# One last stage for selection and output, one transfer for the router weights, expert biases slot by slot, and one semaphore moved out

## The chip, the core and the metric

The kernel runs on one core of one Trainium2 chip. Its engines are TensorE (PE, with PEld for the loading of its weights), VectorE (DVE), ScalarE (ACT), GpSimd (POOL) and SyncE (SP), which here only issues transfers. Each has a program of its own, and they meet at semaphores. The metric is the device time of one execution in microseconds, median of several runs.

## The reference

Four layers of a vision network, each a convolution part and a feed-forward part, with a residual each. The input is x of 4 images, 64 channels, 48 x 48 tokens. Of its parts these matter here:

```python
def _L0_ffn_ref(x, gate_w, gate_b, W1, b1, W2, b2):      # layers 0, 1 and 2 alike, 8 experts
    probs = jax.nn.softmax(xf @ gate_w + gate_b, axis=-1)
    top2_vals, top2_idx = jax.lax.top_k(probs, 2)
    cw = jnp.zeros((N, Ee)).at[jnp.arange(N)[:, None], top2_idx].add(top2_vals)
    def step(acc, params):
        w1, bb1, w2, bb2, we = params
        h = jax.nn.gelu(xf @ w1 + bb1, approximate=False)
        y = h @ w2 + bb2
        return (acc + we[:, None] * y, None)
...
def _L3_ffn_ref(x, attention_mask, wr, br, w1, b1, w2, b2):
    weights = (jnp.einsum('bsd,do->bso', x, wr) + br)[..., 0]      # router weight of each token
    k = max(1, int(0.5 * s)); kk = k - 1
    _, idx = jax.lax.top_k(weights, k)
    sel_idx = idx[:, :kk]                                          # the kk tokens of highest weight
    ...
    y = y * w_sel[..., None]
    processed = jnp.zeros_like(x).at[batch_idx, sel_idx].set(y)
    return processed + x
...
x = x + _L0_conv_ref(_ln_c(x), ...)
t = _to_tokens(x)
t = t + _L0_ffn_ref(_ln_t(t), ...)          # and so on for layers 1, 2 and 3
```

## The kernel before

The tokens X stay in SBUF for the whole kernel as 128 partitions x 72 slots x 64 channels. A partition is a block of 12 x 6 tokens (BY x BX) of one image, 32 partitions an image; a slot is a token of the block; a row is six slots. The work goes in stages, one behind the other: load, l0c (attention of layer 0), l0f (its mixture of experts), l1a, l1w and l1o (layer 1's attention), then an enclosing stage "late" with l2 (in it l1f, the mixture of layer 1 that also prepares the sampling points of layer 2, and l2f) and l3 (l3a, l3f with l3g, and l3s, the selection), and at last the store. A stage (class Stage, lines 39 to 52) has its own memory and semaphores. On leaving it all engines meet at the end of its block (L49); if it owns semaphores, they are cleared and all engines meet once more (L51, L52). An enclosing stage has such an exit too, after that of the last stage in it. Nothing of the next stage starts earlier.

mixture_ffn works in 9 chunks of 8 slots (CH = 8, NCH = 9). For a chunk, TensorE turns the tokens (L1186), computes the gate's logits (L1192), and for each of 2 halves x 8 experts the hidden layer (`up`, L1224 and L1225, two 128x512 matmuls in a reduced fp32 format that add up to full precision). ScalarE applies gelu (L1315). Then, slot by slot, `down(i, k)` multiplies by the second weights: eight 128x64 fp32 matmuls (L1238) into one of two PSUM tiles. VectorE scales each slot's eight results by the experts' weights (`weigh`, L1065), adds them up (L1091), and at the chunk's end adds the sum to X (L1103). It computes the experts' weights as well (L1036 to L1059), for the next chunk, between the slots. The order on TensorE is written out in `chunk(i, ...)`: down(i, k), some `up` of the next half or chunk, turns at k = 1, logits from k = 3. `down(i, k)` waits until VectorE has scaled slot k - 2.

The bias of the second layer, the sum over experts of weight times b2, enters in two ways. In l0f and l1f once a chunk: at k = 4 TensorE turns the chunk's weights (`turn_weights`, L1245), ScalarE copies them (L1311), at k = 6 TensorE multiplies them with a block matrix of the biases (`biases`, L1249, 64 x 512, loaded by eight DMAs at L932), and VectorE adds the product to X ahead of weigh(7) (L1088). In l2f once a slot: ahead of the eight expert matmuls one matmul (L1233) of `two_rows` (a 128x128 tile that is one in two rows) with `b2_parts` (the high and the low part of all biases, 512 wide) fills the PSUM tile with the biases, and the experts add to it; scaling then weights biases and products together. VectorE makes the two parts at the stage's start (L84, L1123, L1125).

The selection l3s finds, for each image, the weight above which 1151 tokens lie. SyncE writes the router weights w (128 x 72) into a table in HBM in image order, with one DMA for each line of blocks (L2555, 16 of them), and loads them back as all 2304 weights of an image in each of its partitions (L2560). VectorE meanwhile adds the residual (L2573), then searches, with one TensorE matmul a round (L2567) for the sum over partitions. At its end it computes `sel`, the weight of a chosen token or zero (L2622 to L2627), scales the branch y with it (L2628) and adds it to X (L2630). Then the store: TensorE turns X row by row (L211, 24 matmuls a row, 288 in all), ScalarE copies each row to its place in an image (L220), and when all twelve are there SyncE stores four images (L228).

## Time and profile before

| | |
|---|---|
| median of 3 runs | 3577.25 us (3576.28 to 3582.61) |
| the profiled execution | 3577.41 us, span 3575.6 us |
| busy share of the span | PE 67%, DVE 68%, POOL 47%, ACT 23% |
| mean granted TensorE clock | 0.760 of full speed |
| l0f, from its first turned weights to its last addition | 394.83 to 618.04 us |
| l1f, the same | 1256.81 to 1492.03 us |
| l3s, from the first router DMA to the last addition | 3462.70 to 3549.06 us |
| store, to the end of the span | 3550.43 to 3575.6 us |

Times in the rows are microseconds from the start of the span. A timeline row is one group of like instructions on an engine: its start, its time, engine, line of the kernel, operation, output and inputs with their shapes, and how many; in brackets how long the engine had been idle before it and what ended that. SPq is SyncE's queue, where an issue's time is not the transfer's. Matmuls overlap, so their starts say more than their ends. Granted clocks of 0.50 and 1.00 are 1.2 and 2.4 GHz.

### The profile page before, as it was taken

What the parts mean: (1) busy time and instruction counts of PE and PEld (TensorE: products, weight loads), DVE (VectorE), ACT (ScalarE), POOL (GpSimd) and SP (SyncE); (2) the same over time, 40 slices, a digit from 0 to 9 for tenths busy, and PEclk for the clock granted to TensorE, in tenths of its full rate; (3) what the DMA queues carried; (4) which work ended last, traced back from release to release, by engine and by line L of the source; (5) the groups of instructions that cost most, each with busy time, mean ns of one, the idle gap of its engine ahead of it and who ended that gap; (6) DMA issues with size and microseconds to landing.
All of it is one profiled execution on the core that took longest, in us unless ns stands there. A gap on an engine that the chain in (4) does not pass through costs nothing. (4 is left out here: it accounts for less than half of the span.)

```text
span 3575.6 us, 35376 instructions
## 1 busy us (share of the span) xinstructions
PE 2394.2 (67%) x13288; PEld 1853.1 (52%) x13288; DVE 2415.5 (68%) x3186; ACT 816.9 (23%) x1354; POOL 1690.4 (47%) x1494
## 2 busy tenths in 40 slices
PE   2887898697777799745677777776724555444541
PEld 2777787595333689622455444555523444433431
DVE  5992788456999399665566666665656666665665
ACT  1341454203332255300111111112201111111100
POOL 2000000204999001077677777751077777777720
PEclk7995899598999799867788888887855555555555
DMA  1000000011000101133233433331043333333311
GB/s 30 1 1 1 10 1 7 2 25 27 1 0 0 47 14 41 54 104 104 77 110 110 118 106 105 110 90 39 4 119 102 102 102 101 101 102 102 101 46 27
DMA packets 128444, 209.82 MB, mean 59 GB/s; under 512 B 46306, under 2 KB 84858, under 8 KB 127527
## 3 DMA queue, kind: packets, MB, share of 16 engines
q0 software_dynamic: 62208, 169.95, 16.4%
q1 hardware_dynamic: 66087, 37.88, 4.2%
q8 instruction: 94, 1.54, 0.2%
q14 instruction: 55, 0.45, 0.0%
HBM read 179.09 MB, written 26.28 MB: 57 GB/s over the span
## 5 line engine op out<-in xcount | busy, mean ns | idle before, releaser
L2083 POOL DMA_INDIRECT l3g_rows<-l_table,l_index x648 | 627.9, 969 | 196.8 <-issue 195.9
L2083 POOL DMA_INDIRECT l2f_rows<-l_table,l_index x648 | 621.4, 959 | 207.3 <-issue 192.3
L2135 PE MATMUL l2f_ps_sampled<-l2f_rows,ident 128*128 128x512 f32 (+1 forms) x1152 | 416.8, 522 | 187.6 <-DVEq L2147 149.6
L2135 PEld LDWEIGHTS l2f_ps_sampled<-l2f_rows,ident 128*128 128x128 f32 x1152 | 215.5, 223 | 393.0 <-issue 198.9
L1813 POOL TENSOR_TENSOR l1w_point<-l1w_hat_x,l1w_hat_a 128x1296 f32<-128x1296 f32 x100 | 291.8, 2954 | 189.3 <-ACT l1w_hat_x L1772 174.6
L2103 DVE TENSOR_TENSOR l2f_rows<-l2f_rows,l2f_ps_near_weight 128x2304 f32<-128x2304 f32 x72 | 183.8, 2553 | 239.3 <-DMA l2f_rows<-l_table,l_index 237.2
L2109 DVE TENSOR_REDUCE l3g_sampled<-l3g_rows 128x576 f32<-128x2304 f32 x72 | 293.4, 4075 | 2.5
L1856 PE MATMUL l1w_ps_acc<-l1w_part,ident 128*128 128x384 f32 x600 | 232.0, 531 | 90.9 <-DVE l1w_part L1833 87.2
L2405 PE MATMUL l3g_ps_out<-l_taps_w,l3g_sampled_t 128*128 128x64 f32 (+1 forms) x720 | 184.3, 428 | 61.2 <-ACT l3g_sampled_t L2443 61.2
L2397 PE MATMUL l3g_ps_turn<-ident,l3g_sampled 128*128 128x128 f32 (+1 forms) x360 | 94.1, 426 | 192.8 <-DVE l3g_sampled L2109 192.8
L1856 PEld LDWEIGHTS l1w_ps_acc<-l1w_part,ident 128*128 128x128 f32 x600 | 113.4, 201 | 209.2 <-DVE l1w_part L1833 142.9
L2405 PEld LDWEIGHTS l3g_ps_out<-l_taps_w,l3g_sampled_t 128*128 128x128 f32 (+1 forms) x720 | 162.5, 321 | 101.9 <-ACT l3g_sampled_t L2443 81.4
L2103 DVE TENSOR_TENSOR l3g_rows<-l3g_rows,l3g_ps_near_weight 128x2304 f32<-128x2304 f32 x72 | 183.2, 2544 | 46.9 <-DMA l3g_rows<-l_table,l_index 46.4
L1315 ACT ACTIVATE l2f_hidden<-l2f_ps_hidden,l2f_b_t 128x512 f32<-128x512 f32 x144 | 93.5, 685 | 365.5 <-PE l2f_ps_hidden L1225 365.4
L2397 PEld LDWEIGHTS l3g_ps_turn<-ident,l3g_sampled 128*128 128x128 f32 (+1 forms) x360 | 63.5, 210 | 204.0 <-DVE l3g_sampled L2109 157.3
L1844 DVE TENSOR_REDUCE l1w_ps_share<-l1w_point 128x144 f32<-128x1296 f32 x100 | 150.3, 1503 | 5.1 <-POOL l1w_point L1813 5.0
L2410 PE MATMUL l3g_ps_turn<-ident,l3g_parts 128*128 128x128 f32 x72 | 17.7, 428 | 201.4 <-DVE l3g_parts L2503 201.4
L1235 PEld LDWEIGHTS l2f_ps_expert<-l2f_w,l2f_hidden 128*128 128x128 f32 x1152 | 144.8, 197 | 3.7
L1238 PE MATMUL l0f_ps_expert<-l0f_w,l0f_hidden 128*128 128x64 f32 x1152 | 139.7, 276 | 8.8 <-DVE l0f_scaled L1065 7.3
L1238 PEld LDWEIGHTS l1f_ps_expert<-l1f_w,l1f_hidden 128*128 128x128 f32 x1152 | 138.7, 192 | 12.1 <-DVE l1f_scaled L1065 6.0
L1238 PEld LDWEIGHTS l0f_ps_expert<-l0f_w,l0f_hidden 128*128 128x128 f32 x1152 | 135.7, 193 | 14.0 <-DVE l0f_scaled L1065 10.2
L1235 PE MATMUL l2f_ps_expert<-l2f_w,l2f_hidden 128*128 128x64 f32 x1152 | 140.6, 277 | 0.0
(523 smaller groups left out, 5045.9 us busy)
## 6 DMA issues: line engine op xcount, KB each, us to landing
l2f_rows<-l_table,l_index POOLq DMA_INDIRECT x648, 2.8
l3g_rows<-l_table,l_index POOLq DMA_INDIRECT x648
l_table<-l_xp SPq DMA_DIRECT2D x24, 320.0 KB
l_table<-late_xn SPq DMA_DIRECT2D x24, 320.0 KB
l_table<-l1f_next_zeros SPq DMA_DIRECT2D x4, 648.0 KB
load_x_channels<-in_x SPq DMA_DIRECT2D x4, 576.0 KB
v_image<-l_v_halo SPq DMA_DIRECT2D x16, 144.0 KB
out<-store_out_channels SPq DMA_DIRECT2D x4, 576.0 KB
```

The costliest lines, as they stand in the source:

```text
L1235: mm = pe.matmul(ps_y[k % 2][:, e], hidden[:, e, k * P:(k + 1) * P], w2[:, e], start=False, stop=(e == E_N - 1))
L1238: mm = pe.matmul(ps_y[k % 2][:, e], hidden[:, e, k * P:(k + 1) * P], w2[:, e], start=True, stop=True)
L1315: act.activation(hidden[:, e, half * BANK:(half + 1) * BANK], ps_h[e % NH_BUF][:], ACT.Gelu, bias=b1_t[:, e:e + 1])\
L1813: pool.tensor_tensor(point[n % 2][:], hat_x[e][:], hat_a[(q * N + d) % 2][:], ALU.mult).then_inc(s["point"], 1)
L1844: dve.tensor_reduce(share[:, n % 2 * QS * HEADS:(n % 2 + 1) * QS * HEADS], point[n % 2][:].rearrange("p s (h k) -> p (s h) k", k=K2), AX, ...
L1856: mm = pe.matmul(acc[:, i, 0:BX * C], ident[:], part[n % 2][:, i * BX * C:(i + 1) * BX * C], start=(m == 0), stop=(m == NSTEP - 1))
L2083: pool.indirect_dma_start(out=self.rows[s % NBUF][:, k], out_offset=None, in_=self.table, in_offset=bass.IndirectOffsetOnAxis(ap=self.inde ...
L2103: dve.tensor_tensor(rows, rows, w.unsqueeze(2).to_broadcast([P, K2 * CORNERS, C]), ALU.mult).then_inc(self.weighed, 1)
L2109: return dve.tensor_reduce(self.sampled[n % 2][:], self.rows[n][:].rearrange("p k (r c) -> p k c r", c=C), AX, ALU.add)\
L2135: mm = pe.matmul(out, self.ident[:], self.gather.rows[n][:, points, q * C:(q + 1) * C], start=(q == 0), stop=(q == CORNERS - 1))
L2397: mm = pe.transpose(ps_t[k % 2][0:cols.stop - cols.start, m * P:(m + 1) * P], v[:, cols], ident[:])
L2405: mm = pe.matmul(ps_o[k % 2][:, 0:C], vt[k % 2][rows, m], taps_w[rows, m], start=(m == 0), stop=(m == NPAIR - 1))
```

## The change

It has four parts. First, select and store_tokens become select_and_store, one stage: scaling and adding go row by row (twelve rows, 128x384 each), the scaling of the next row written ahead of the addition of this one; TensorE waits for each row's addition, not for all of X; the store's stage is gone. Second, the table of the router weights keeps the order of partitions and slots, so that one DMA writes it, and the constant place_row is permuted to match. Third, l0f and l1f take the biases slot by slot, as l2f does, and turn_weights, biases, copy_weights and the addition of the bias are gone. Fourth, the semaphore table_written of stage l2 is now made in the enclosing stage "late", so that stage l2 owns none.

```diff
@@ mixture_ffn, sync @@
-            if sampling:
-                sp.wait_ge(s["zero"], 2)
-                for r in (0, LOW_ROW):
-                    sp.dma_start(b2[r:r + 1], w("b2").rearrange("e c -> (e c)").unsqueeze(0)).then_inc(s["b2"], 16)
-            else:
-                sp.wait_ge(s["zero"], 1)
-                for k in range(CH):
-                    sp.dma_start(b2_block[k * E_N:(k + 1) * E_N, k * C:(k + 1) * C], w("b2")).then_inc(s["b2"], 16)
+            sp.wait_ge(s["zero"], 2)
+            for r in (0, LOW_ROW):
+                sp.dma_start(b2[r:r + 1], w("b2").rearrange("e c -> (e c)").unsqueeze(0)).then_inc(s["b2"], 16)
@@ vector @@
-                    if k == CH - 1 and not sampling:
-                        x = X[:, i * CH:(i + 1) * CH, :]
-                        dve.wait_ge(s["bias"], i + 1)
-                        dve.tensor_tensor(x, x, ps_bias.rearrange("p (k c) -> p k c", c=C), ALU.add).then_inc(s["bias_added"], 1)
                     weigh(k)
...
-            if sampling:
-                dve.wait_ge(s["b2"], 16 * 2)
...
+            dve.wait_ge(s["b2"], 16 * 2)
+            high = whole[:, 0:E_N * C]
+            split(high_part(dve, high, b2[:]))
+            split(dve.tensor_copy(b2_parts[:].bitcast(F32R), high))
+            low = slice(LOW_ROW, LOW_ROW + 1)
+            split(dve.tensor_tensor(b2_parts[low].bitcast(F32R), b2[low], high[low], ALU.subtract))
@@ tensor @@
-                if sampling:
-                    pe.matmul(ps_y[k % 2][:].rearrange("p e c -> p (e c)"), two_rows[:].bitcast(F32R), b2_parts[:].bitcast(F32R), start=True, stop=False)
...
-                else:
-                    for e in range(E_N):
-                        mm = pe.matmul(ps_y[k % 2][:, e], hidden[:, e, k * P:(k + 1) * P], w2[:, e], start=True, stop=True)
+                pe.matmul(ps_y[k % 2][:].rearrange("p e c -> p (e c)"), two_rows[:].bitcast(F32R), b2_parts[:].bitcast(F32R), start=True, stop=False)
+                for e in range(E_N):
+                    mm = pe.matmul(ps_y[k % 2][:, e], hidden[:, e, k * P:(k + 1) * P], w2[:, e], start=False, stop=(e == E_N - 1))
...
-                    if not sampling and k == 4:
-                        turn_weights(i, last_chunk)
-                    if not sampling and k == 6:
-                        biases(i)
@@ select_and_store @@
-            for b in range(B):
-                for Y in range(NY):
-                    p = (b * NY + Y) * NX
-                    sp.dma_start(w_dram[b, Y * BY:(Y + 1) * BY].rearrange("i (X j) -> X i j", j=BX),
-                                 w[p:p + NX].rearrange("p (i j) -> p i j", j=BX)).then_inc(s["w_stored"], 16)
-            sp.wait_ge(s["w_stored"], 16 * B * NY)
+            sp.dma_start(w_dram, w).then_inc(s["w_stored"], 16)
+            sp.wait_ge(s["w_stored"], 16)
...
+            for i in range(BY):
+                pe.wait_ge(s["row"], i + 1)
+                if i >= 2:
+                    pe.wait_ge(s["copied"], i - 1)
...
-            link(dve.tensor_tensor(y, y, sel[:].unsqueeze(2).to_broadcast([P, S, C]), ALU.mult))
             dve.wait_ge(s["base"], 1)
-            link(dve.tensor_tensor(X[:, 0:S], X[:, 0:S], y, ALU.add))
...
+            scale_row(0)
+            for i in range(BY):
+                if i + 1 < BY:
+                    scale_row(i + 1)
+                row = slice(i * BX, (i + 1) * BX)
+                dve.wait_ge(s["scaled"], i + 1)
+                dve.tensor_tensor(X[:, row], X[:, row], y[:, row], ALU.add).then_inc(s["row"], 1)
@@ bass_metaformer @@
-        store_tokens(nc, X, ident, out)
+            written2 = late.sem("first_table_written")
```

The end of VectorE's program, in l3s (sel is the weight of the chosen tokens, l3f_y the branch), stands before as:

```order
L2625 TENSOR_SCALAR l3s_sel<-l3f_w,l3s_cut 128x72
L2626 TENSOR_TENSOR l3s_sel<-l3s_sel,l3s_tied 128x72
L2627 TENSOR_TENSOR l3s_sel<-l3s_sel,l3f_w 128x72
L2628 TENSOR_TENSOR l3f_y<-l3f_y,l3s_sel 128x4608
L2630 TENSOR_TENSOR X<-X,l3f_y 128x4608
L49 UNCONDITIONAL_BRANCH
```

and now begins as:

```order
L2556 TENSOR_TENSOR l3s_sel<-l3s_sel,l3s_tied 128x72
L2557 TENSOR_TENSOR l3s_sel<-l3s_sel,l3f_w 128x72
L2562 TENSOR_TENSOR l3f_y<-l3f_y,l3s_sel 128x384 x2
L2570 TENSOR_TENSOR X<-X,l3f_y 128x384
L2562 TENSOR_TENSOR l3f_y<-l3f_y,l3s_sel 128x384
L2570 TENSOR_TENSOR X<-X,l3f_y 128x384
L2562 TENSOR_TENSOR l3f_y<-l3f_y,l3s_sel 128x384
L2570 TENSOR_TENSOR X<-X,l3f_y 128x384
L2562 TENSOR_TENSOR l3f_y<-l3f_y,l3s_sel 128x384
```

Two long operations have become 24, in which scaling and addition of neighbouring rows alternate.

On TensorE, in l0f, the slots k = 6 and 7 of a chunk, the first of the next and the work between them (L1238 are the experts, L1224 and L1225 the hidden layer, L1192 the logits, L1249 the biases of the chunk; l0f_b_block the block matrix) stand before as:

```order
L1192 MATMUL l0f_ps_turn<-l0f_gate_w,l0f_xt 128x8 x2
L1238 MATMUL l0f_ps_expert<-l0f_w,l0f_hidden 128x64 x8
L1224 MATMUL l0f_ps_hidden<-l0f_xt,l0f_w_high 128x512
L1225 MATMUL l0f_ps_hidden<-l0f_xt,l0f_w_low 128x512
L1224 MATMUL l0f_ps_hidden<-l0f_xt,l0f_w_high 128x512
L1225 MATMUL l0f_ps_hidden<-l0f_xt,l0f_w_low 128x512
L1249 MATMUL l0f_ps_turn<-l0f_b_block,l0f_weight_t 128x512
L1192 MATMUL l0f_ps_turn<-l0f_gate_w,l0f_xt 128x8 x2
L1238 MATMUL l0f_ps_expert<-l0f_w,l0f_hidden 128x64 x16
```

and now (L1171 the experts, L1161 and L1162 the hidden layer, L1131 the logits) as:

```order
L1131 MATMUL l0f_ps_turn<-l0f_gate_w,l0f_xt 128x8 x2
L1169 MATMUL l0f_ps_expert<-l0f_b_parts,l0f_two_rows 128x512
L1171 MATMUL l0f_ps_expert<-l0f_w,l0f_hidden 128x64 x8
L1161 MATMUL l0f_ps_hidden<-l0f_xt,l0f_w_high 128x512
L1162 MATMUL l0f_ps_hidden<-l0f_xt,l0f_w_low 128x512
L1161 MATMUL l0f_ps_hidden<-l0f_xt,l0f_w_high 128x512
L1162 MATMUL l0f_ps_hidden<-l0f_xt,l0f_w_low 128x512
L1131 MATMUL l0f_ps_turn<-l0f_gate_w,l0f_xt 128x8 x2
L1169 MATMUL l0f_ps_expert<-l0f_b_parts,l0f_two_rows 128x512
L1171 MATMUL l0f_ps_expert<-l0f_w,l0f_hidden 128x64 x8
L1169 MATMUL l0f_ps_expert<-l0f_b_parts,l0f_two_rows 128x512
L1171 MATMUL l0f_ps_expert<-l0f_w,l0f_hidden 128x64 x8
```

The bias matmul of the chunk in front of the last logits is gone, and each slot has one of its own, L1169, ahead of its eight experts.

On SyncE, at the start of l1f (l1f_b is either bias, late_base the base positions of the sampling points), the weights' loads stand before as:

```order
L923 DMA l1f_b<-in_L_ffn_b 8x128
L924 DMA l1f_w<-in_L_ffn_W 128x8x64
L932 DMA l1f_b_block<-in_L_ffn_b 8x64 x8
L723 DMA late_base<-in_base_y 128x648
L723 DMA late_base<-in_base_x 128x648
L724 DMA late_image_base<-in_image_base 128x1
L725 DMA l1f_next_pw<-in_L_conv_pw_w 64x64
L726 DMA l1f_next_off_w<-in_L_conv_off_w 18x64
```

and now as:

```order
L879 DMA l1f_b<-in_L_ffn_b 8x128
L880 DMA l1f_w<-in_L_ffn_W 128x8x64
L883 DMA l1f_b<-in_L_ffn_b 1x512 x2
L686 DMA late_base<-in_base_y 128x648
L686 DMA late_base<-in_base_x 128x648
L687 DMA late_image_base<-in_image_base 128x1
L688 DMA l1f_next_pw<-in_L_conv_pw_w 64x64
L689 DMA l1f_next_off_w<-in_L_conv_off_w 18x64
```

Eight issues for the block matrix have become two, and the loads behind them follow six issues earlier.

## Rows read from the trace of the kernel before

**Rows 1.** Chain that ended last, in order of time: start us, us, what.

```profile
3550.43 10.96 PE store_ps_channels L211 x288
```

**Rows 2.** Timeline of the end: start us, us, engine, line, operation, [idle before].

```profile
3544.10 4.96 DVE L2630 TENSOR_TENSOR X<-X,l3f_y 128x4608 f32<-128x4608 f32 x1
...
3552.02 0.55 ACT L220 ACTIVATE store_out_channels<-store_ps_channels 128x192 f32<-128x192 f32 x2 [95.92 <-PE store_ps_channels L211]
3553.30 0.55 ACT L220 ACTIVATE store_out_channels<-store_ps_channels 128x192 f32<-128x192 f32 x2 [0.73 <-PE store_ps_channels L211]
3554.44 1.25 ACT L220 ACTIVATE store_out_channels<-store_ps_channels 128x192 f32<-128x192 f32 x4 [0.59 <-PE store_ps_channels L211]
...
3561.42 0.55 ACT L220 ACTIVATE store_out_channels<-store_ps_channels 128x192 f32<-128x192 f32 x2
3561.99 6.10 SPq L228 DMA_DIRECT2D out<-store_out_channels  x4
```

**Rows 3.** Windows in the store: stretch, us, five engines' busy us, PEclk, DMA.

```profile
3552.00:3554.00 2.00, 2.00 (x43) 2.00 (x42) 0.00 (x0) 1.10 (x4) 0.00 (x0) 0.50 0.00 0
3554.00:3556.00 2.00, 2.00 (x67) 1.92 (x65) 0.00 (x0) 1.10 (x4) 0.00 (x0) 0.97 0.00 0
```

**Rows 4.** Timeline of the selection's start.

```profile
3462.70 5.69 SPq L2555 DMA_DIRECT2D router_weights<-l3f_w  x16
...
3469.51 1.71 SPq L2560 DMA_DIRECT2D l3s_all_w<-router_weights  x4
3477.30 0.06 DVE L2575 MEMSET l3s_key<- 128x1 int32 x1 [9.60 <-DMA l3s_all_w<-router_weights]
```

**Rows 5.** Windows, one chunk of l0f.

```profile
475.75:502.73 26.98, 26.11 (x189) 23.28 (x188) 23.64 (x47) 13.97 (x23) 1.64 (x1) 1.00 0.01 1
```

**Rows 6.** Waits of PE in l0f and l1f: total us, times, longest.

```profile
PE l0f_ps_expert L1238 <- DVE l0f_scaled L1065: 7.3, 8, 1.2
...
PE l1f_ps_expert L1238 <- DVE l1f_scaled L1065: 2.7, 8, 1.0
```

**Rows 7.** Timeline at the start of l3a, VectorE.

```profile
2487.42 0.56 DVE L1460 TENSOR_TENSOR l3a_halo_parts<-late_xn,l3a_halo_parts 128x384 f32<-128x384 f32 x1
2487.90 4.46 DVE L84 TENSOR_SCALAR l3a_halo_parts<-late_xn 128x384 int32<-128x384 int32 x1
```

**Rows 8.** Timeline of four slots of l2f, TensorE.

```profile
2457.12 0.40 PE L1233 MATMUL l2f_ps_expert<-l2f_b_parts,l2f_two_rows 128*128 128x512 f32 x1
2457.36 1.90 PE L1235 MATMUL l2f_ps_expert<-l2f_w,l2f_hidden 128*128 128x64 f32 x16
2459.06 0.47 PE L1233 MATMUL l2f_ps_expert<-l2f_b_parts,l2f_two_rows 128*128 128x512 f32 x1
...
2461.07 0.48 PE L1233 MATMUL l2f_ps_expert<-l2f_b_parts,l2f_two_rows 128*128 128x512 f32 x1
```

**Rows 9.** Timeline of one chunk of l0f.

```profile
465.48 1.04 PE L1186 MATMUL l0f_ps_turn<-ident,l0f_parts 128*128 128x128 f32 x8
...
467.39 2.00 PE L1238 MATMUL l0f_ps_expert<-l0f_w,l0f_hidden 128*128 128x64 f32 x16 [0.87 <-DVE l0f_scaled L1065]
...
475.75 0.27 PE L1245 MATMUL l0f_ps_turn<-ident,l0f_weight 128*64 128x128 f32 x1
...
475.86 0.51 PE L1192 MATMUL l0f_ps_turn<-l0f_gate_w,l0f_xt 128*128 128x8 f32 x4
...
482.41 0.39 PE L1225 MATMUL l0f_ps_hidden<-l0f_xt,l0f_w_low 128*128 128x512 f32 x1
...
483.78 0.61 PE L1192 MATMUL l0f_ps_turn<-l0f_gate_w,l0f_xt 128*128 128x8 f32 x4
...
486.50 0.68 DVE L1088 TENSOR_TENSOR X<-X,l0f_ps_turn 128x512 f32<-128x512 f32 x1
```

**Rows 10.** Timeline at the start of l1f.

```profile
1212.97 3.02 SPq L932 DMA_DIRECT2D l1f_b_block<-in_L_ffn_b  x8
...
1220.42 0.47 PE L747 MATMUL l1f_ps_next_turn<-ident,l1f_next_pw 64*64 64x64 f32 x2 [14.18 <-DMA l1f_next_off_w<-in_L_conv_off_w]
```

**Rows 11.** Timeline at the start of l0f, VectorE.

```profile
372.08 0.22 DVE L1036 TENSOR_TENSOR l0f_prob<-l0f_ps_turn,l0f_gate_b 128x64 f32<-128x64 f32 x1 [3.68 <-PE l0f_ps_turn L1192]
```

More of the change, by code:

```diff
@@ L900, in mixture_ffn @@
             "gate", "w1", "w2", "b1", "b2", "zero", "b1_t", "b1_copied", "const", "split", "dve", "norm", "var", "rstd", "shifted", "exp", "xn", "turned",
-            "xt", "logits", "logits_read", "h", "gelu", "y", "y_read", "added", "weight_t", "weight_copied", "bias", "bias_added")}
-        SHIFT_STEPS, GATE_STEPS = 3, 16
-        ps_bias = ps_t[:, 1] if not sampling else None
+            "xt", "logits", "logits_read", "h", "gelu", "y", "y_read", "added")}
         if points:
@@ L1209, in _ @@
             pe.wait_ge(s["b1_copied"], 1)
-            pe.wait_ge(s["split"], 6 if sampling else 3)
-            pe.wait_ge(s["const"], CONSTS)
+            pe.wait_ge(s["split"], 6)
+            pe.wait_ge(s["const"], 3)
             pe.wait_ge(s["w2"], 16)
-            if not sampling:
-                pe.wait_ge(s["b2"], 16 * CH)
             def up(c, half, e):
@@ L1350, in chunk @@
                     gelu(i + 1, 0, e)
-                    if not sampling and e == 1:
-                        copy_weights(i)
                     if points and i >= 2 and e == E_N - 3:
@@ L1369, in _ @@
                     points.copy_turned(act, m)
-            if not points and not sampling:
-                copy_weights(NCH - 1)
             if points:
@@ L2179, with deformable_conv_and_selective_ffn @@
                  "first_row": ([P, 1], F32), "places": ([P, S], F32), "place_row": ([P, TOKENS], F32)}
-def deformable_conv_and_selective_ffn(nc, X, xn, table, written, bases, ident, A):
+def deformable_conv_and_selective_ffn(nc, X, xn, table, written, bases, ident, A, out):
     with Stage(nc, "l3") as keep:
@@ L2546, in select @@
         ps_c = st.ps("digit", [P, 1])
-        s = {n: st.sem(n) for n in ("dve", "w_stored", "w_all", "hit", "digit", "base")}
+        oc = st.sb("out_channels", [P, GB, H, W])
+        ps = [st.ps(f"channels{n}", [P, BX, GB, NY, NX]) for n in range(2)]
+        s = {n: st.sem(n) for n in ("dve", "w_stored", "w_all", "hit", "digit", "base", "scaled", "row", "turned", "copied", "stored")}
         block = st.block()
@@ L2567, in _ @@
                 pe.matmul(ps_c[:], group_ones[:], digit[:], start=True, stop=True).then_inc(s["digit"], 1)
+            for i in range(BY):
+                pe.wait_ge(s["row"], i + 1)
+                if i >= 2:
+                    pe.wait_ge(s["copied"], i - 1)
+                for j in range(BX):
+                    for g in range(P // C):
+                        h = slice(g * C, (g + 1) * C)
+                        mm = pe.matmul(ps[i % 2][h, j], X[:, i * BX + j, :], ident[:, h], start=True, stop=True)
+                mm.then_inc(s["turned"], 1)
+        @block.scalar
+        def _(act):
+            oc_v = oc[:].rearrange("p t (Y i) (X j) -> p t Y i X j", i=BY, j=BX)
+            for i in range(BY):
+                act.wait_ge(s["turned"], i + 1)
+                for t in range(GB):
+                    last = act.activation(oc_v[:, t, :, i], ps[i % 2][:, :, t].rearrange("p j Y X -> p Y X j"), ACT.Copy)
+                last.then_inc(s["copied"], 1)
         @block.vector
```

107 lines of the change are left out of this document (27 added, 80 removed).

## The prediction

> **What bounds the kernel now.** No engine is full over the whole span, so I read the stages that the change touches, from the end backwards. The profiled execution took 3577.41 us, 1.8 us more than its span of 3575.6, and 0.16 us more than the median of the three runs (3577.25); the sum below is made against the profiled execution.
>
> I began with the chain that ended last [rows 1]. Its long piece is the store's 288 matmuls, 10.96 us from 3550.43, and the output DMAs are issued only behind it. The timeline of that end [rows 2] shows the stages one after the other. The selection's last two operations on X, scaling L2628 and addition L2630, are two instructions of equal length on VectorE, back to back, so the first began at 3544.10 - 4.96 - 0.03 = 3539.11 and the second ends at 3549.06. TensorE waits for all of it and for two stage exits (3549.06 to 3550.43, 1.37 us, 0.69 each). Then ScalarE follows TensorE row by row: 1.28 and 1.14 us between the first three rows, 0.78 for the other nine (3554.44 to 3561.42), and the four output DMAs start at 3561.99. The slow first rows are TensorE's clock: granted 0.50 until 3554, 0.97 after it [rows 3], that is 1.2 and 2.4 GHz. Nothing else runs there, so every microsecond of overlap in this stretch shortens the kernel.
>
> Next, the entry into the selection [rows 4]. SyncE issues sixteen small DMAs (5.69 us), waits for them, issues four, and VectorE stands idle for 9.60 us until those have landed. This too is bare.
>
> Last, the two mixtures l0f and l1f. There TensorE is the engine that works nearly all the time (26.11 of the 26.98 us of a chunk of l0f), and it sometimes waits for VectorE (eight waits in each) [rows 5, 6], so what is added to TensorE counts unless a wait gives way for it.
>
> **The change part by part.**
>
> *Selection and store as one stage.* The two long operations become 24 of 128x384. Their work is the same, plus what an instruction costs by itself. In the trace an addition of that shape takes 0.56 us, yet an independent successor starts 0.48 us after its start [rows 7]. After the change each operation's neighbour is another row's, so I take 0.475: the last addition starts at 3539.11 + 23 x 0.475 = 3550.03 and ends at 3550.59. (A twelfth of 4.96 is 0.413, the least possible: 24 x 0.413 = 9.9 us, end at 3549.0.) TensorE meanwhile turns row i as soon as it is added, rows becoming ready every 0.95 us. Its first three rows, at the low clock, cost 1.59 (start to the first copy), 1.28 and 1.14; after that 0.78 a row, so that it has caught up with VectorE at about the ninth row. What is left behind the last addition: 0.06 for the handover, 0.78 for the row, 0.31 for the drain (1.59 less 1.28), and 0.57 from the last copies to the DMA issue, together 1.7. The output DMAs start at 3552.3 instead of 3562.0: **-9.7**. At best -11.1 (0.413 us each).
>
> A rule speaks against the split, and its price is a rival below. The Trainium skill, VectorE: DVE Perf Modes, section on the TRN2 errata, says that operations from SBUF pay a fixed latency per instruction, so that one large tile pays it once and many small ones each time, and advises 512 elements or more; its addition formula, (N + 151) / 0.96 ns, gives 557 ns at 384, an estimate that agrees with the 0.56 us of the row, and 24 of them would take 13.4 us instead of my 11.5. The row's start-to-start of 0.48 says that part of this latency is overlapped when the next instruction is independent.
>
> *One more exit behind the output.* Before, the exits of l3s and of the enclosing stage lay ahead of the store; now both lie behind the output's landing, where one lay: **+0.7**. (The two that vanish ahead of the store are already in the -9.7.)
>
> *The semaphore moved outwards.* Stage l2 then owns none, and its exit (clear and barrier) is not emitted: **-0.7**. The wait for the table itself stands where it stood.
>
> *Router weights.* One DMA instead of sixteen. Before, the first issue was at 3462.70 and the four broadcast loads began at 3469.51; the sixteenth issue is at about 3462.70 + 15 x 0.36 = 3468.1, so they follow the last issue by 1.4 us. A single transfer of 36 KB could land as soon (then -5.4), or cost 3.0 (then -3.8); no row shows its shape. I take 2.0: **-4.8**. VectorE, which adds the residual meanwhile, is free from 3467.7 (3477.30 - 9.60), still earlier than the loads land (3477.30 - 4.8 = 3472.5). The loads move the same bytes.
>
> *Biases per slot, added.* Each of 72 slots in l0f and in l1f gets one 128x512 matmul ahead of its eight experts. l2f does this already, and its rows give the price at the full clock [rows 8]: 0.24 us where it follows an up matmul of its own kind (2457.12 to 2457.36); 0.32 where it follows expert matmuls, since a slot with it takes 2.01 (2459.06 to 2461.07) and without it 1.70 (2457.36 to 2459.06). In the written order 20 slots of l0f and 68 of l1f follow an up matmul, 52 and 4 something else. l0f: 20 x 0.235 + 52 x 0.32 = +21.3. l1f: 68 x 0.235 + 4 x 0.32 = +17.3.
>
> *Biases per chunk, removed.* From the rows of l0f [rows 9]: turning the weights costs 0.11 (475.75 to 475.86); with the bias matmul the logits start at 483.78, without it one step of 0.23 behind the last up matmul, 482.64: 1.14. So 1.25 a chunk, nine chunks, in either mixture: -11.3 and -11.3. VectorE loses its bias addition of 0.68 ahead of weigh(7).
>
> *Waits that give way.* In l0f the third slot of a chunk waits for VectorE's scaling. The eight turns start at 465.48, 0.11 apart, so TensorE could have gone on at 466.36, and it starts at 467.39: 1.03, of which the view counts 0.87. The view of waits gives 7.3 us in eight for l0f and 2.7 in eight for l1f [rows 6]; with 0.16 more for each, 8.6 and 4.0. VectorE's own chain up to that point becomes shorter by the bias addition, TensorE's longer by about three slots' extra, 0.9; 0.68 + 0.9 is more than 1.03, so the wait disappears and VectorE has waits of its own left. Net: l0f 21.3 - 11.3 - 8.6 = **+1.4**, l1f 17.3 - 11.3 - 4.0 = **+2.0**. If none of these waits gave way, 12.6 more.
>
> *Start of l1f.* Two bias DMAs instead of eight on SyncE: 6 x 3.02 / 8 = 2.3 us sooner for everything queued behind [rows 10], among it the offset weights for which TensorE waits 14.18 us. Bounds 0 and -2.3; the queues are nearly idle there, so **-2.0**. In l0f nobody waits for such a transfer. The three new operations of VectorE at each start (about 0.68 each, as the 128x512 addition) lie in its idle time before the first logits, 3.68 us in l0f [rows 11]; uncovered they would cost 2.0 a stage. GpSimd's added memsets lie ahead of a transfer wait.
>
> **Sum:** -9.7 + 0.7 - 0.7 - 4.8 + 1.4 + 2.0 - 2.0 = -13.1, so 3564.3 from 3577.41. I say 3564.3.
>
> **The rivals.**
>
> A. *TensorE pays the bias matmuls in full, slower.* Place: the down steps of l0f and l1f. If the removed bias matmuls only hid a wait that stays, and none of VectorE's waits gives way, all 21.3 + 17.3 = 38.6 us remain against the -16.5 of the other terms: 3577.41 + 22.1 = 3599.5. It decides the sign once more than 16.5 of the 38.6 stay. For it: TensorE is busy nearly all the time there [rows 5]. Against it: the removed 1.14 us are bare on TensorE in the rows, and the waits are VectorE's.
>
> B. *TensorE stays at its low clock in the merged stage.* Before, it worked without a break from 3550.43 on and was granted the high level from about 3554 [rows 1, 3]; with rows coming every 0.95 us it has to wait once it is ahead, and it comes from a selection in which it is nearly idle. Then each row costs 1.28: first copy at 3540.68 + 1.59 = 3542.27, the twelfth 11 x 1.28 later, DMAs at 3556.9, gain 5.1 instead of 9.7: 3568.9. Against it: at 1.28 a row it is behind VectorE and never waits, as before. The Trainium skill, TensorE: Matmul & The Clock Gate, section on HAM oscillation, describes matmul bursts that are shorter than the waits between them and start each time at the low clock again; no row here shows that for waits of a fraction of a microsecond.
>
> C. *VectorE pays each row operation in full.* 0.56 plus a handover of 0.03 is 0.59: last addition at 3539.11 + 14.2 = 3553.3, DMAs at 3555.0, gain 7.0: 3567.0. Against it stand the 0.48 of [rows 7]; for it, that every addition now waits for its scaling's signal.
>
> D. *The waits move along.* VectorE follows TensorE through the chunk, so that the added time comes out at the same places and the 12.6 us stay: 3576.9, no change.
>
> **How the numbers follow.** Forecast 62 in 100, with its own range of 3560 to 3569 (router -3.8 to -5.4, output -8.5 to -11.1, start of l1f 0 to -2.3, mixtures two or three us either way). B 12, C 10, D 10, A 6. The range goes from 3557 to 3571: below by the best bounds of output and router together, above over B and C, leaving out A, D and a little of the rest. A measurement here can tell 0.2%, 7.2 us, from no change. The forecast, B and C lie below 3570.1, though B by little: faster 0.82. D and the upper fringe of B: same 0.12. A: slower 0.06.
>
> **What would show it.** In the profile after: 24 operations of VectorE about 0.475 us apart in starts and output DMAs some 13.2 us behind the first of them; a granted clock that rises within the store; the four loads about 2 us behind the one router DMA; chunk pitches 0 to 0.4 us longer than before (26.98 in l0f [rows 5]) with no wait of the third slot left; the next stage's weights about 2 us sooner in l1f. The prediction is wrong if the pitch of a chunk grows by 1 us or more, if the store's rows stay 1.28 apart, or if the single router transfer lands as late as the sixteen did.

## The result, and the profile after

The changed kernel takes 3557.96 us, median of 5 runs (3556.91 to 3562.14), against 3577.25 of the kernel before in the same comparison. The ratio is 0.9944 with a 95% interval of 0.9930 to 0.9957: 15 to 25 us faster, 19.3 in the medians. The forecast was 3564.3 with a range of 3557 to 3571. The direction held and the time lies in the range, 6.3 us under the forecast; some steps missed, on either side. The time lies 1 us above the range's lower end, and 2.2 us of the gain stand in stages that the change does not touch (third line of the table), so the number owes a part to chance.

The span of the profiled execution went from 3575.6 to 3555.0. Read from the starts of the same instructions in both timelines, the 20.6 us came from here:

| stretch | before, us | after, us | difference | forecast |
|---|---|---|---|---|
| start of the span to l0f | 358.4 | 358.6 | +0.2 | 0 |
| l0f, to the start of l1a | 261.4 | 257.0 | -4.4 | +1.4 |
| l1a, l1w, l1o | 587.8 | 585.6 | -2.2 | 0 |
| l1f, to the start of l2f | 304.9 | 305.7 | +0.8 | 0.0 (start -2.0, chunks +2.0) |
| l2f, to the start of l3a | 974.0 | 972.6 | -1.4 | -0.7 (the exit) |
| l3a and l3g, to the router DMA | 976.1 | 976.2 | +0.1 | 0 |
| router DMA to the first step of the search | 14.6 | 9.1 | -5.5 | -4.8 |
| search, to the first scaling | 61.8 | 61.8 | 0.0 | 0 |
| first scaling to the output DMAs | 22.9 | 14.2 | -8.7 | -9.7 |
| output DMAs to the end | 13.6 | 14.2 | +0.6 | +0.7 |

The end of the kernel after, in its timeline, answers to [rows 2]:

```profile
3526.69 1.03 DVE L2562 TENSOR_TENSOR l3f_y<-l3f_y,l3s_sel 128x384 f32<-128x384 f32 x2
3527.64 0.55 DVE L2570 TENSOR_TENSOR X<-X,l3f_y 128x384 f32<-128x384 f32 x1
3528.11 0.55 DVE L2562 TENSOR_TENSOR l3f_y<-l3f_y,l3s_sel 128x384 f32<-128x384 f32 x1
...
3528.24 12.01 PE L2487 MATMUL l3s_ps_channels<-ident,X 128*64 128x64 f32 x288 [3.66 <-DVE X L2570]
...
3529.84 0.55 ACT L2496 ACTIVATE l3s_out_channels<-l3s_ps_channels 128x192 f32<-128x192 f32 x2 [80.61 <-PE l3s_ps_channels L2487]
...
3531.12 0.55 ACT L2496 ACTIVATE l3s_out_channels<-l3s_ps_channels 128x192 f32<-128x192 f32 x2 [0.73 <-PE l3s_ps_channels L2487]
...
3532.40 0.55 ACT L2496 ACTIVATE l3s_out_channels<-l3s_ps_channels 128x192 f32<-128x192 f32 x2 [0.73 <-PE l3s_ps_channels L2487]
...
3533.68 0.55 ACT L2496 ACTIVATE l3s_out_channels<-l3s_ps_channels 128x192 f32<-128x192 f32 x2 [0.73 <-PE l3s_ps_channels L2487]
...
3534.42 0.55 ACT L2496 ACTIVATE l3s_out_channels<-l3s_ps_channels 128x192 f32<-128x192 f32 x2 [0.19 <-PE l3s_ps_channels L2487]
...
3540.86 6.10 SPq L2472 DMA_DIRECT2D out<-l3s_out_channels  x4
```

VectorE's operations start 0.47 us apart, and TensorE starts behind the first addition. But the first copies are 1.28 apart, four rows long. The windows say why, as [rows 3] did before:

```profile
3528.00:3530.00 2.00, 1.76 (x32) 1.76 (x34) 2.00 (x6) 0.16 (x1) 0.00 (x0) 0.50 0.00 0
...
3532.00:3534.00 2.00, 2.00 (x50) 2.00 (x48) 2.00 (x5) 0.88 (x4) 0.00 (x0) 0.60 0.00 0
3534.00:3538.00 4.00, 4.00 (x121) 3.69 (x117) 4.00 (x9) 2.71 (x12) 0.00 (x0) 1.00 0.02 4
```

The granted clock is 0.50 until after 3532, and TensorE, now behind VectorE, never catches up quite: even at 1.00 the last eight rows follow each other 0.82 us apart on average.

The start of the selection, to be read beside [rows 4]:

```profile
3455.82 0.33 SPq L2463 DMA_DIRECT2D router_weights<-l3f_w  x1
...
3457.32 1.72 SPq L2467 DMA_DIRECT2D l3s_all_w<-router_weights  x4
3464.93 0.06 DVE L2505 MEMSET l3s_key<- 128x1 int32 x1 [4.10 <-DMA l3s_all_w<-router_weights]
```

One issue, and the four loads follow 1.50 us behind it; the search waits 4.10 us instead of 9.60.

A chunk of l0f on TensorE, beside [rows 9]:

```profile
449.16 0.51 PE L1131 MATMUL l0f_ps_turn<-l0f_gate_w,l0f_xt 128*128 128x8 f32 x4
449.52 0.48 PE L1169 MATMUL l0f_ps_expert<-l0f_b_parts,l0f_two_rows 128*128 128x512 f32 x1
449.84 1.89 PE L1171 MATMUL l0f_ps_expert<-l0f_w,l0f_hidden 128*128 128x64 f32 x16
451.54 0.48 PE L1161 MATMUL l0f_ps_hidden<-l0f_xt,l0f_w_high 128*128 128x512 f32 x1
...
465.66 1.03 PE L1125 MATMUL l0f_ps_turn<-ident,l0f_parts 128*128 128x128 f32 x8
466.68 0.49 PE L1169 MATMUL l0f_ps_expert<-l0f_b_parts,l0f_two_rows 128*128 128x512 f32 x1
```

A slot with its bias matmul takes 0.32 + 1.70 us, as in l2f, and the third slot's bias follows the eight turns after 1.02 us, where it had been 1.91. The chunk repeats every 26.44 us, 0.54 less than before. In the view of waits those of TensorE in l0f and l1f, beside [rows 6], have become one each (the view leaves out the shortest ones; for l1f see below):

```profile
PE l0f_ps_expert L1169 <- DVE l0f_scaled L1013: 0.4, 1, 0.4
...
PE l1f_ps_expert L1169 <- DVE l1f_scaled L1013: 0.5, 1, 0.5
```

### The profile page after: what moved, and what is told of

It reads as the page before. It is cut to its first block and busy times, and to the rows that moved or that the text cites. A ratio compares the mean times of both kernels' runs of the same rounds, so it can differ in the third digit from the quotient of the medians.

```text
span 3555.0 us, 35463 instructions
## 1 busy us (share of the span) xinstructions
PE 2394.9 (67%) x13378; PEld 1869.5 (53%) x13378; DVE 2410.6 (68%) x3196; ACT 813.2 (23%) x1336; POOL 1692.3 (48%) x1500
## 5 line engine op out<-in xcount | busy, mean ns | idle before, releaser
L1171 PEld LDWEIGHTS l2f_ps_expert<-l2f_w,l2f_hidden 128*128 128x128 f32 x1152 | 144.0, 196 | 3.6
L1171 PEld LDWEIGHTS l1f_ps_expert<-l1f_w,l1f_hidden 128*128 128x128 f32 x1152 | 139.7, 192 | 5.6
L1171 PEld LDWEIGHTS l0f_ps_expert<-l0f_w,l0f_hidden 128*128 128x128 f32 x1152 | 139.9, 192 | 3.8
L1171 PE MATMUL l2f_ps_expert<-l2f_w,l2f_hidden 128*128 128x64 f32 x1152 | 139.8, 276 | 0.0
L1743 DVE TENSOR_TENSOR l1w_part<-l_v_halo,l1w_ps_share 128x1152 f32<-128x1152 f32 x100 | 135.4, 1354 | 3.5
```

Source lines behind the costliest of these rows:

```text
L1171: mm = pe.matmul(ps_y[k % 2][:, e], hidden[:, e, k * P:(k + 1) * P], w2[:, e], start=False, stop=(e == E_N - 1))
L1743: dve.tensor_tensor(part[n % 2][:].rearrange("p (i m c) -> p i m c", i=QR, c=HD), v_h[:, q * QR + d:(q + 1) * QR + d, e * HEADS:(e + BX) * ...
```

## The experiments

The single parts first, put into the kernel before; where a run starts from the changed kernel, called "after", its text says so. A chunk's pitch is the time from its last operation on X to that of the next chunk. Medians of different comparisons don't compare to the microsecond: that of the kernel before lies between 3575.4 and 3580.8 in them.

**before_again**, the kernel before without an edit.

> The unchanged kernel, once more with a profile. Theory: of the 20.6 us between the two profiles some 4 come from stretches that the change does not touch or only by their place in time: l1a (222.2 before, 220.3 after), the chunk of l0f in which the granted clock fell to 0.94 (28.4 instead of 27.0), l2f (960.6 and 959.6). If these are chance of one execution, this profile shows l1a anywhere from 220 to 222.5 and the slow chunk elsewhere or not at all, and the span differs from 3575.6 by 1 to 4. Rival: the low stretches come at the same places in every execution of the same code; then l1a is 222.2 within 0.2, the slow chunk is again the fifth, and the change itself (by moving these stages earlier) gained those 4 us.

Median 3576.73 us (3573.2 to 3586.8); the profile's span is 3573.7. l1a took 219.9 us against 222.2, though nothing differs: a stage that the change does not touch moves by 2 us from one execution to the next, so the 2.2 us of the table's third line need not be the change's. (Over all fourteen profiles l1a takes 222.2 in four and 219.9 to 220.9 in ten, with and without the change.) The slow chunk of l0f, however, came again as the fifth interval between its additions, 28.43 us, as in the first profile. For l1a it is chance; the slow chunk is in five of the six profiles with the biases per chunk in l0f.

**l0f_only.** The biases per slot in l0f alone:

```diff
-        if sampling_of:
+        slot = bool(sampling_of) or name in ("l0f",)
+        if slot:
...
-                if sampling:
+                if slot:
                     pe.matmul(ps_y[k % 2][:]..., two_rows[:].bitcast(F32R), b2_parts[:].bitcast(F32R), start=True, stop=False)
```

> Before, with the biases per slot in l0f alone. By the prediction's price (0.32 us for a bias matmul behind fp32 matmuls) and its waits the stage l0f would be 1.4 longer than before. Theory from the profile after: the experts behind fp32 work take 1.79 a slot without a bias matmul ahead and 1.70 with one, so that the net price is 0.23 in all slots: chunk pitch 26.44 instead of 26.98, stage 3.0 us shorter, and 4.4 shorter where the profile of before had its slow chunk. Whole kernel: 3572 to 3575 by the theory, 3578 to 3579 by the prediction.

The stage shows the theory's figures: chunks of 26.44 us, no slow one, and 253.8 us from its first to its last operation, as after (253.8), where the kernels with the biases per chunk have 258.5 in five profiles and 257.0 in one. The kernel's time shows little of it: 3575.91 us, ratio 0.9977 (0.9953 to 1.0002), since l2f, l3a and l3g, untouched, took 1.0, 1.8 and 2.1 us more in this profile than in the first.

**l1f_only.** The same with `name in ("l1f",)`.

> Before, with the biases per slot in l1f alone. Prediction: start 2.0 to 2.3 sooner, chunks together 2.0 longer, so no change. Theory from the profile after: start 2.4 sooner, chunk pitch 29.12 instead of 28.57 (the third slot still waits, 0.26 against 0.44), so the stage is 0.8 longer: 3578. Rival: the longer pitch of l1f comes from what the other parts of the change moved (an earlier stage, other traffic on the queues); then the pitch here stays within 0.3 of 28.57.

The chunks of l1f repeat every 29.12 us (28.56 before), and l1f's first to last operation took 304.4 us instead of 302.9. The pitch is the theory's, and the rival, a pitch within 0.3 of 28.57, fell; but the stage grew by 1.5 where the theory had 0.8. The kernel took 3581.57 us, ratio 0.9994 (0.9971 to 1.0016), and the profiled execution, 3575.64, was its fastest of ten; where the other nine spent 5 us more, no profile shows.

**l0f_no_bias.** The bias matmul is left out in l0f of the changed kernel (its output lacks the experts' second bias there; the experts then start their sums themselves):

```diff
-                pe.matmul(ps_y[k % 2][:]..., two_rows[:].bitcast(F32R), b2_parts[:].bitcast(F32R), start=True, stop=False)
+                if name != "l0f":
+                    pe.matmul(ps_y[k % 2][:]..., two_rows[:].bitcast(F32R), b2_parts[:].bitcast(F32R), start=True, stop=False)
...
-                    mm = pe.matmul(ps_y[k % 2][:, e], ..., start=False, stop=(e == E_N - 1))
+                    mm = pe.matmul(ps_y[k % 2][:, e], ..., start=(name == "l0f"), stop=(name == "l0f" or e == E_N - 1))
```

> The changed kernel without any bias of the experts in l0f: the bias matmul of each slot is left out there, everything else is as after. It prices the matmul by itself. Theory: six slots of a chunk behind fp32 work go back to 1.79 without it, so that the chunk loses 8 x 0.23 = 1.9 us: pitch 24.6 (waits for VectorE aside, which hold it back). Prediction's price: 6 x 0.32 + 2 x 0.23 = 2.4, pitch 24.05. If waits for VectorE appear the slots themselves decide: 1.79 by the theory, 1.70 by the prediction.

It took 3552.59 us, ratio 0.9921 (0.9898 to 0.9943). In its timeline TensorE's experts behind the logits (L1172), and what follows them:

```profile
501.70 1.98 PE L1172 MATMUL l0f_ps_expert<-l0f_w,l0f_hidden 128*128 128x64 f32 x16
503.49 0.48 PE L1161 MATMUL l0f_ps_hidden<-l0f_xt,l0f_w_high 128*128 128x512 f32 x1
```

501.70 to 503.49 is 1.79 us for the slot, where with the bias matmul ahead it is 1.70: the theory's figure. So the eight bias matmuls of a chunk cost 6 x (0.32 - 0.09) + 2 x 0.23 = 1.84 us, not 2.38. The chunk's pitch, 25.42, is only 1.02 below that of after, because the third slot waits for VectorE again (1.70 us from the first of the turns to the experts, where in after the bias matmul follows after 1.02).

**tail_only.** select_and_store and the single router transfer, without the biases and the semaphore.

> Before, with the merged selection and store by rows and the single router transfer; biases and semaphore as before. Prediction: -9.7 - 4.8 + 0.7 = -13.8 of 3577.3, so 3563.5. By the profile after: output DMAs 14.2 us behind the first scaling instead of 22.9 (-8.7), selection's start -5.5, end +0.5, together -13.7. Rival: in the merged kernel a part of the gain comes from TensorE's clock, whose grid against the stage is moved by what happens earlier; then the first rows take other times than 1.28 and the stretch differs from 14.2 by 0.5 to 2.

Median 3567.34 us, ratio 0.9951 (0.9925 to 0.9977). From the first scaling to the output DMAs 13.44 us, better than after's 14.17: here the clock was high before the fourth row. From the router DMA to the search it took 10.35 us, a gain of 4.2 and not 5.5: the loads began 1.51 us behind the issue here too, but the last two of the four were issued 0.7 us later. The untouched l2f, l3a and l3g took 3.3, 1.7 and 1.6 us more in this profile than in the first. The windows over the rows:

```profile
3544.00:3546.00 2.00, 2.00 (x46) 2.00 (x44) 2.00 (x6) 0.95 (x4) 0.00 (x0) 0.53 0.00 0
3546.00:3550.00 4.00, 3.92 (x127) 3.71 (x124) 4.00 (x9) 2.65 (x10) 0.00 (x0) 1.00 0.01 4
```

**router_only.** The one transfer and the permuted place_row alone.

```diff
-            for b in range(B):
-                for Y in range(NY):
-                    p = (b * NY + Y) * NX
-                    sp.dma_start(w_dram[b, Y * BY:(Y + 1) * BY]..., w[p:p + NX]...).then_inc(s["w_stored"], 16)
+            sp.dma_start(w_dram, w).then_inc(s["w_stored"], 16)
```

> Before, with the single router transfer (and the permuted place_row) alone. Prediction: -4.8 (bounds -3.8 and -5.4); by the profile after -5.5: the four loads start 1.5 us behind the one issue. Rival: the loads land sooner for another reason in the merged stage; then less than 4 is gained here. Kernel 3571.5 to 3572.5 by the theory.

Median 3573.30 us, ratio 0.9980 (0.9966 to 0.9994). From the router DMA to the search 9.15 us instead of 14.60, the loads 1.50 behind the issue: -5.5, by the transfer alone. Over the nine profiles with the single transfer this stretch lies between 9.0 and 10.35 us (10.35 in tail_only, 10.34 in l0f_no_bias), so the gain between 4.2 and 5.6.

**sem_only.** The semaphore moved out alone; nothing else is changed.

> Before, with the semaphore moved outwards alone: one exit less between l2f and l3a. Prediction -0.7, profile after -0.4 in that place; within the noise of the timing, so the profile decides: from the last scaling of l2f (10.5 us to the first operation of l3a before) 9.8 to 10.1. Rival: nothing, since the exit's time lies beside the drain of the table's stores; then 10.5.

From the last scaling of l2f to the first operation of l3a 9.82 us, against 10.52 in four kernels with the inner semaphore: -0.70, as forecast (in after it is 10.10, in l1f_chunk_late below, with l1f's biases per chunk, 9.8; what takes the other 0.28 in after was not found). The time, 3575.51 us, ratio 0.9994 (0.9977 to 1.0010), cannot show so little. It holds something else: the profiled execution took 3588.18, and four of the twelve took 3587 or more. In it the last chunk of l1f runs at the low clock from its third slot on, and the stage's two last additions to X stand 35.0 us apart instead of 23.0:

```profile
1470.00:1480.00 10.00, 9.03 (x54) 8.07 (x52) 9.33 (x22) 3.98 (x7) 0.00 (x0) 0.80 0.01 2
1480.00:1485.00 5.00, 5.00 (x26) 4.89 (x25) 1.72 (x2) 1.87 (x5) 0.00 (x0) 0.50 0.00 0
1485.00:1490.00 5.00, 5.00 (x25) 5.00 (x26) 2.48 (x4) 0.27 (x1) 0.22 (x1) 0.50 0.00 0
```

TensorE is busy without a break and is granted 0.50 all the same. What came ahead is a wait for VectorE, at the third slot of that chunk (the clock fell 1.8 us after it):

```profile
1474.08 2.04 PE L1238 MATMUL l1f_ps_expert<-l1f_w,l1f_hidden 128*128 128x64 f32 x16 [0.97 <-DVE l1f_scaled L1065]
```

**l1f_chunk_late.** The changed kernel with l1f back at the biases per chunk, their loads behind those of the points:

```diff
             if points:
                 points.sync_start(sp)
+            if not slot:
+                for k in range(CH):
+                    sp.dma_start(b2_block[k * E_N:(k + 1) * E_N, k * C:(k + 1) * C], w("b2")).then_inc(s["b2"], 16)
```

> The changed kernel, but l1f with the biases once a chunk as before, and their eight loads issued behind those of the sampling points' weights. Theory: the start keeps what fewer loads in front gave (logits 15.1 us behind the stage's first operation or sooner, 17.5 before), and the chunk pitch is 28.56 again instead of 29.12: l1f 299.5 to 300.5 long, against 303.7 in after and 302.4 in before; kernel 3 to 4 us faster than after. Rival: the start is set by something else that the move lays bare, the zeros of the table behind the loads for example; then l1f is 302 or more.

3567.02 us, 9 more than after (5 by the ratios), ratio 0.9959 (0.9945 to 0.9973): far from the forecast gain. The chunks are 28.57 again, as expected. But the last one has the fault of sem_only: it took 34.65 us, and l1f 313.2 in all. Without these 11.6 us l1f would have 301.5, between the theory's 300.5 and the rival's 302, so the run decides nothing between them. The other five executions, 3562 to 3568, have no profile. The clock fell there in front of a wait-free stretch once more:

```profile
1465.00:1475.00 10.00, 9.04 (x49) 8.13 (x49) 7.80 (x16) 3.55 (x7) 0.00 (x0) 0.73 0.00 0
1475.00:1480.00 5.00, 5.00 (x25) 4.89 (x26) 1.72 (x2) 0.59 (x1) 0.00 (x0) 0.50 0.01 3
1480.00:1485.00 5.00, 5.00 (x26) 5.00 (x25) 3.87 (x6) 0.27 (x1) 1.64 (x1) 0.50 0.00 0
```

The wait ahead of it stands on TensorE's timeline too: 1.36 us from the start of the last hidden-layer matmul to the experts, where 0.23 is usual. All seven profiles with the biases per chunk in l1f have that step, and in the other five the clock stayed high. In the seven with the biases per slot in l1f the longest step, there to the bias matmul, is 0.92 us or less, and in none does the clock fall before l1f's last slot.

**warm.** The changed kernel with matmuls without use (fillers) behind the last three digit matmuls, to have the clock up when the rows come:

```diff
                 pe.matmul(ps_c[:], group_ones[:], digit[:], start=True, stop=True).then_inc(s["digit"], 1)
+                left = len(KEY_SHIFTS) + len(PLACE_STEPS) - 1 - r
+                for _ in range(90 if left == 0 else 50 if left < 3 else 0):
+                    pe.matmul(ps_w[0:C], ident[:, 0:C], ident[:, 0:C], start=True, stop=True)
```

> The changed kernel with 50 to 90 idle-filling 128x64 matmuls behind each of the last three digit matmuls of the selection, so that TensorE has work ahead of the store's rows. The store's first four rows took 1.28 us each at the granted clock of 0.50, and the output DMAs began 1.0 later than forecast (-8.7 instead of -9.7). If the clock is the cause, it is now at 1.00 when the first row comes, the rows follow VectorE at 0.95, and the output DMAs begin about 13.2 us behind the first scaling instead of 14.2: -1.0. Rival: the rows are held by the copies or by the additions' signals; then 14.2 stays. If the filling matmuls delay the first row, the stretch is longer than 14.2.

3569.30 us, ratio 0.9970 (0.9957 to 0.9982), slower than after: each of them ran as two passes, 50 took 7.5 us, and the digits and the first row waited behind them (67.6 us of search, 18.8 from the first scaling to the output DMAs). It tells nothing on the question.

**warm2.** The same with 22, 22 and 30 of them.

> As the run called warm, with fewer filling matmuls (22, 22 and 30), since those of warm were two passes each and lay in front of the digits and of the first row. Theory, that the clock at the first row decides: the rows then follow VectorE, output DMAs 13.2 us behind the first scaling (14.17 in after, 13.44 and 13.57 in two other kernels with the merged stage, where the clock rose earlier). Rival: 14.2 whatever the clock, since the copies or the signals hold the rows.

The window over the second and third row, and the rows:

```profile
3529.00:3531.00 2.00, 1.96 (x52) 1.69 (x54) 2.00 (x5) 0.68 (x3) 0.00 (x0) 1.00 0.04 8
```

```profile
3529.90 0.78 PEld L2491 LDWEIGHTS l3s_ps_channels<-ident,X 128*64 128x64 f32 x24 [0.16 <-DVE X L2574]
3529.93 0.55 ACT L2500 ACTIVATE l3s_out_channels<-l3s_ps_channels 128x192 f32<-128x192 f32 x2 [80.33 <-PE l3s_ps_channels L2491]
...
3530.87 0.55 ACT L2500 ACTIVATE l3s_out_channels<-l3s_ps_channels 128x192 f32<-128x192 f32 x2 [0.38 <-PE l3s_ps_channels L2491]
...
3531.81 0.55 ACT L2500 ACTIVATE l3s_out_channels<-l3s_ps_channels 128x192 f32<-128x192 f32 x2 [0.39 <-PE l3s_ps_channels L2491]
...
3540.60 6.10 SPq L2473 DMA_DIRECT2D out<-l3s_out_channels  x4
```

At a granted clock of 1.00 the copies follow each other at VectorE's pace, 0.94 us, and the output DMAs start 13.18 us behind the first scaling, the forecast's 13.2. The search lost 0.5 to the fillers. The kernel took 3556.87 us, ratio 0.9933 (0.9916 to 0.9951); the 1.1 us between its median and that of after are too few to be told from chance.

**halves.** The changed kernel with the output in two halves:

```diff
-            sp.wait_ge(s["copied"], BY)
-            for b in range(B):
+            rows = lambda t: t.rearrange("c (Y i) x -> c Y i x", i=BY)
+            for lo, hi in ((0, 6), (6, BY)):
+                sp.wait_ge(s["copied"], hi)
+                for b in range(B):
...
+                    sp.dma_start(rows(out[b])[:, :, lo:hi], rows(oc[g * C:(g + 1) * C, t])[:, :, lo:hi]).then_inc(s["stored"], 16)
```

> The changed kernel with the output stored in two halves, rows 0 to 5 of each block as soon as they are copied, rows 6 to 11 at the end: eight DMAs with pieces of 1152 bytes instead of four with whole images. In after the four transfers keep the DMA engines full for 10.4 us behind the last copy. If the first half moves beside the second half of the rows, the end comes 4 to 5 us sooner (9 to 10 us behind the last copy instead of 14.2). Rival: the smaller pieces or the eight issues cost as much as the overlap gives (an issue took 1.5 us): then the end stays at 13 to 15 us.

3552.94 us (3551.7 to 3557.8), ratio 0.9925 (0.9911 to 0.9939). The first issue comes 8.3 us behind the first scaling and the end 21.9 instead of 28.3. Of these 6.4 us 5.5 lie behind the last copy (8.7 us from there to the end, 14.2 in after), a little more than the expected 4 to 5; the other 0.9 come from the clock, which had risen here by the second copy (rows 0.76 and 0.89 apart from there on). In the windows of after (first) the DMA share, second from the end, is zero while the rows run and 1 behind them; in those of halves (second) it rises beside the rows:

```profile
3540.00:3542.00 2.00, 0.25 (x9) 0.11 (x4) 0.00 (x0) 0.55 (x2) 0.00 (x0) 1.00 0.00 0
3542.00:3544.00 2.00, 0.00 (x0) 0.00 (x0) 0.00 (x0) 0.00 (x0) 0.00 (x0) 0.96 1.06 221
```

```profile
3537.00:3539.00 2.00, 2.00 (x61) 1.85 (x59) 2.00 (x5) 1.27 (x5) 0.00 (x0) 1.00 0.77 164
3539.00:3541.00 2.00, 1.45 (x46) 1.31 (x42) 0.14 (x1) 1.45 (x6) 0.00 (x0) 1.00 0.96 221
```

**halves_warm.** The changed kernel with both, 16, 22 and 30 fillers.

> The output in halves as in the run halves, and filling matmuls as in warm2, 16, 22 and 30 of them so that none lies in front of a digit. In halves the end came 21.9 us behind the first scaling (28.3 in after), the clock still low for the first rows; in warm2 the high clock gave 1.0. If both add up, the end comes 20.9 to 21.2 behind the first scaling and the kernel is about 1 us under halves (3552.9), 6 under after (3558.0). Rival: with the first half's transfer on the way the last rows, not the first ones, decide, or the fillers delay the selection (61.8 from the key to the first scaling) by what they give: then 21.9 and no gain over halves.

3551.56 us (3549.7 to 3555.6), ratio 0.9936 (0.9922 to 0.9949), the lowest median of all, though its ratio is not below that of halves (0.9925). The two do not add up as expected: the end comes 21.8 us behind the first scaling, as in halves, where the clock was already up from the second copy on. The half microsecond gained is that of the search (61.3 instead of 61.8), whose last digit matmuls run at the high clock (two in 0.13 us instead of 0.23).

## Why the prediction was right, and where not

*Selection and output.* The mechanism was right, the size 1.0 off. VectorE's pace was 0.47, the 0.475 of [rows 7], and the 24 operations took 11.3 us (3526.69 to 3538.03). Rival C, 14.2 us for the same operations, fell. The rule of the Trainium skill, VectorE: DVE Perf Modes, section on the TRN2 errata, that small operations each pay the latency anew, would by its formula have made 13.4 of it, an estimate with which the trace does not agree. The step that missed is "after that 0.78 a row, so that it has caught up": the low clock lasted four rows instead of three, a row behind them took 0.82, and the DMAs started 2.8 us behind the last addition, not 1.7. In four profiles of the merged stage without fillers the stretch is 13.44, 13.57, 14.17 and 14.17, and with the clock up 13.18 (warm2). So rival B named the cause, but not its extent: the clock rises within the store. And it stays up when TensorE waits for each row: in warm2 those waits are 0.16 us. The Trainium skill, TensorE: Matmul & The Clock Gate, section on HAM oscillation, describes matmul bursts that start at the low clock again behind waits longer than themselves; with waits as short as these the trace does not show it.

*Router.* -5.5 against -4.8, just past the best bound of -5.4: the transfer and its landing are 1.50 us together (router_only and after alike), the taken 2.0 too much. That all 5.5 came about is partly luck, since the landing of the four loads varies by over a microsecond (tail_only).

*Price of the bias matmul in l0f.* This step failed. "A slot with it takes 2.01 and without it 1.70" compared two slots that both had a bias matmul ahead: the 1.70 was read from the experts of l2f behind L1233. Behind logits or other experts they take 1.79 (in l0f before 476.22 to 478.01, behind logits; in l0f_no_bias 501.70 to 503.49). The net price is 0.23 wherever the slot stands, 72 x 0.23 = 16.6 instead of 21.3 for l0f. What was removed was sized too small as well, by 0.11 a chunk: behind the chunk's bias matmul the logits took 0.47 us to the experts instead of 0.36.

*Waits.* In l0f they gave way, as forecast, and with them a stretch at the low clock that the sum had not: it cost the fifth interval between additions 1.5 us in five of the six profiles with the biases per chunk in l0f, and is in none of the seven with them per slot. -4.7, -1.5 and 0.11 for each of nine chunks make +1.4 into -5.8; measured -4.4. In the middle of the stage it closes (1.84 - 1.36 - 1.03 = -0.55 a chunk, measured -0.54). But the last two intervals between additions grew by 0.04 and 0.13 instead of shrinking, and the step from l0f to l1a by 0.3. In the first profile the low clock lasts from 523.08 to 526.49, while TensorE works without a break:

```profile
523.00:526.50 3.50, 3.50 (x15) 3.11 (x15) 3.36 (x6) 1.17 (x2) 0.00 (x0) 0.51 0.00 0
```

It begins 1.4 us after the longest of l0f's waits, 1.24 us, has ended. That the waits cause the stretch is argued, not shown: l1f_only has the same wait of 1.24 us and no such chunk.

*l1f.* Here "-4.0" failed: the third slot is still held up, by 0.26 instead of 0.44 us a chunk (0.38 instead of 0.23 from the last hidden layer to the bias matmul, 0.34 instead of 0.23 from there to the experts), which is most of why a chunk in the middle of the stage grew by 0.55 and not by 0.2 (its eight intervals together by 2.4). The start gave 2.4 (bound 2.3): the offset weights' wait ends at 10.3 us into the stage instead of 12.8. But the first addition to X keeps only 1.0 of it (60.9 us into the stage instead of 61.9): the first hidden layers end 0.45 later behind that wait, and the first chunk is longer as well. Behind the last addition the stage became 0.6 shorter. That makes -1.0 + 2.4 - 0.6, the table's +0.8.

```profile
1206.00 0.72 SPq L883 DMA_DIRECT2D l1f_b<-in_L_ffn_b  x2
...
1211.63 0.47 PE L710 MATMUL l1f_ps_next_turn<-ident,l1f_next_pw 64*64 64x64 f32 x2 [11.74 <-DMA l1f_next_off_w<-in_L_conv_off_w]
```

*Semaphore.* -0.70 alone, as forecast, -0.4 in the changed kernel. *Exit behind the output*: +0.6, near the forecast +0.7.

*What stays open.* The single parts do not add up. Against before_again, in the same comparison, their medians are -0.8 (l0f_only), +4.8 (l1f_only) and -9.4 (tail_only), with some -1 for the semaphore (sem_only, from another comparison) together -6, where the whole change has 19. Stages that no edit touches took other times in these profiles (l2f 958 to 964 us, l3a 94.8 to 97.0, l3g 875 to 878), which covers a part; the rest, the 5 us of l1f_only above all, was not settled.

## What to carry to other kernels

Price an added instruction by the difference of two stretches that differ in that instruction alone, in the same surroundings: its neighbour may get shorter by a good part of it. Where one engine's stage follows another's piece by piece, look for a transfer that waits for the last piece; here halving the output brought the end 5.5 us closer to the last copy. And read single stages from profiles before adding up medians of separately tried parts: untouched stages moved by as much as the parts were worth.

## What the runs showed of the hardware

Experts' fp32 matmuls of 128x64 behind logits or other experts take 1.79 us for sixteen instructions, behind a 128x512 matmul in the reduced format 1.70. A single transfer of 36 KB from SBUF to HBM was through, from its issue to the issues that waited for it, in 1.50 us. TensorE can be granted the low clock in the middle of unbroken work: in sem_only and l1f_chunk_late within the last chunk of l1f, which took 35.0 and 34.7 us instead of 23.0, and for a stretch of l0f in five profiles, each time 1.4 to 2.2 us after a wait of about a microsecond (0.97 to 1.24 us). The same waits left the high clock as it was in one profile for l0f and in five for l1f, so what decides is not shown. And four output transfers of 576 KB keep the DMA engines full for 10 us, which a store in one piece leaves bare.
